# One loop of ticks for the first five stages of an attention and FFN kernel

### Which function is being tuned?

```python
# block 1: auto-correlation attention, 16 heads of 16 channels
Q = linear(layernorm(x), Wq, bq); K = linear(ctx, Wk, bk); V = linear(ctx, Wv, bv)
corr = irfft(rfft(Q) * conj(rfft(K)))                    # over the tokens
corr_mean = corr.mean(channels of the head)
top_w, top_idx = top_k(corr_mean, top_k); top_w = softmax(top_w)
out = sum_i top_w[i] * roll(V, top_idx[i])
x = x + linear(out, Wo, bo)
# block 2: a linear map in the frequency domain, which folds into one 256 x 256 matrix
x = x + real(ifft(fft(layernorm(x)) @ w)) + bias
# block 3: sampling attention: offsets and weights from layernorm(x), values from ctx
off, attw = layernorm(x) @ w_off + b_off, softmax(layernorm(x) @ w_attw + b_attw)
v = ctx @ w_value + b_value
x = x + (samples of v at off, weighted by attw) @ w_out + b_out
# block 4: FFN of 768 hidden channels; weights rounded to 4 bits in blocks, activations to 16 bits
x = x + act_qdq(gated product) @ lpbq_dequant(w_down).T
```

### Which lines change?

The loops of stages 1 to 4 become one loop over ticks t, one sequence per stage and tick: stage 1 from t = 0, the inverse from 32 (S3), the folded FFN from 64 (S4), the sampling projections from 96 (S5). Norms are finished per group of 8 sequences inside the loop, the first one for 4 sequences. Delays are found per group of 8, spread over ticks. Loads of x and context alternate, biases are loaded first and split in a layout of 124 partitions x 16; the Fourier constants are loaded late. Copies of the context ahead of TensorE are dropped. The inverse gets one product per 128 channels: V is swapped by halves on ScalarE, and GpSimd forms the second product and the sum. The three instructions of the Q and K products become one. Fold and weight turns are placed on ticks of the later stages.

```diff
+LN_PARTS = {
+    1: (slice(0, 4), slice(4, 8), slice(8, 16), slice(16, 24), slice(24, B)),
+    2: tuple(slice(g * GRP, (g + 1) * GRP) for g in range(B // GRP)),
+    3: tuple(slice(g * GRP, (g + 1) * GRP) for g in range(B // GRP)),
+    4: (slice(0, 28), slice(28, B)),
+}
+S3, S4, S5 = B, 2 * B, 3 * B
+TICKS = S5 + B + 2 * GRP
+FOLD_TICKS = [48, 50, 52, 54, 57, 59]
+GW_TICKS = list(range(S4 + 6, S4 + 24, 2))
+DEQ_TICKS = [t for t in range(8, 60) for _ in range(1 if t % 8 in (4, 6, 7) or t < 22 or t >= S3 else 2)
+             if not (t < 22 and t % 8 in (4, 6, 7))][:B]
...
         def _(sp):
-            for i in range(8):
+            def load(i):
                 sp.dma_start(x_sb[:, i * XL:(i + 1) * XL, :], xr[:, i * XL:(i + 1) * XL, :]).then_inc(load_x[i], 16)
-            for i in range(8):
                 sp.dma_start(c_sb[:, i * XL:(i + 1) * XL, :], cr[:, i * XL:(i + 1) * XL, :]).then_inc(load_ctx[i], 16)
+
+            load(0)
+            load(1)
             sp.wait_ge(bias_split, 4)
-            sp.dma_start(bias3[:], bpart[:]).then_inc(bias_placed, 16)
+            for k in range(3):
+                sp.dma_start(bias3[k:k + 1, :], bpart[:, k, :]).then_inc(bias_placed, 16)
+            for i in range(2, 8):
+                load(i)
...
             def product_b(b, s):
+                pool.wait_ge(what_done, b // GRP + 1)
+                pool.wait_ge(v_swapped, b + 1)
                 if late(b, 2):
                     pool.wait_ge(inv_done, b - 1)
+                else:
+                    pool.wait_ge(proj_done, B - 1 + b)
                 nc.gpsimd.tensor_tensor(
-                    ab[:, s, 1, :].rearrange("p (h d) -> p h d", h=H),
-                    vhat[:, at(b), :].rearrange("p o (h d) -> p (o h) d", h=H),
+                    mix[:, s, 1, :].rearrange("p (h d) -> p h d", h=H),
+                    vswap[:, s, :].rearrange("p (h d) -> p h d", h=H),
                     what[:, 1, at(b * H, H)].unsqueeze(2).broadcast_to([128, H, DH]),
                     ALU.mult).then_inc(pb_done, 1)
+                pool.wait_ge(pa_done, b + 1)
+                pool.wait_ge(pb_done, b + 1)
+                nc.gpsimd.tensor_tensor(mix[:, s, 0, :], mix[:, s, 0, :], mix[:, s, 1, :], ALU.add).then_inc(mixed, 1)
...
+            def swap_v(b, s):
+                act.wait_ge(v_copied, b + 1)
+                if late(b, 2):
+                    act.wait_ge(pb_done, b - 1)
+                v = vhat[:, b, :]
+                nc.scalar.activation(vswap[0:64, s, :], v[64:128], ACT.Copy)
+                nc.scalar.activation(vswap[64:128, s, :], v[0:64], ACT.Copy).then_inc(v_swapped, 1)
...
             def inverse(b, s):
-                pe.wait_ge(pa_done, b + 1)
-                pe.wait_ge(pb_done, b + 1)
+                pe.wait_ge(mixed, b + 1)
...
                 for c in range(DC):
-                    mm(bank[4 + s][:, c * 128:(c + 1) * 128], ab[:, s, 0, c * 128:(c + 1) * 128], IA, start=True, stop=False)
-                    last = mm(bank[4 + s][:, c * 128:(c + 1) * 128], ab[:, s, 1, c * 128:(c + 1) * 128], IB, start=False, stop=True)
+                    last = mm(bank[s][:, c * 128:(c + 1) * 128], mix[:, s, 0, c * 128:(c + 1) * 128], INV, start=True, stop=True)
                 last.then_inc(inv_done, 1)
...
+            for t in range(TICKS):            # TensorE
+                nth(t, 0, transform)
+                nth(t, 1, project)
+                for k, lag in enumerate((11, 16, 18)):
+                    if 0 <= t - lag < B and (t - lag) % GRP == 0:
+                        roll_pe((t - lag) // GRP, k)
+                nth(t, S3 + 1, inverse)
+                nth(t, S3 + 2, project_out)
+                if t in FOLD_TICKS:
+                    fold_half(FOLD_TICKS.index(t))
+                nth(t, S4, turn2)
+                nth(t, S4 + 1, frequency_ffn)
+                if t in GW_TICKS:
+                    turn_gw(GW_TICKS.index(t))
+                if t >= S5:
+                    tick_pe((t - S5) // GRP, (t - S5) % GRP)
...
             def products(b, s):
...
-                q, k = q_sb[:, s, :], bank[2 + s][:, D:2 * D]
-                V.tensor_tensor(ab[:, s, 0, :], q, k, ALU.mult)
-                V.tensor_tensor(ab[0:64, s, 1, :], q[0:64], k[64:128], ALU.mult)
-                V.tensor_tensor(ab[64:128, s, 1, :], q[64:128], k[0:64], ALU.mult).then_inc(prod_done, 1)
+                k = bank[2 + s][:, D:2 * D]
+                V.tensor_tensor(ab[:, s], qq[:, s], k.unsqueeze(1).broadcast_to([128, 2, D]), ALU.mult).then_inc(prod_done, 1)
...
+            for t in range(TICKS):            # VectorE
+                nth(t, S3, product_a)
+                nth(t, 0, norm0)
+                nth(t, 2, products)
+                nth(t, 3, head_sums)
...
+                for k, lag in enumerate((12, 14, 15)):
+                    if 0 <= t - lag < B and (t - lag) % GRP == 0:
+                        roll_dve((t - lag) // GRP, k)
+                for i in range(B):
+                    if DEQ_TICKS[i] == t:
+                        dequantise(i, i % 2)
+                nth(t, S3 + 3, add_att)
+                nth(t, S3 + 4, moments_of(x1_done))
+                nth(t, S4, norm2)
+                nth(t, S4 + 2, add_freq)
+                nth(t, S4 + 3, moments_of(x2_done))
+                for n, stage in ((2, S3 + 1), (3, S4)):
+                    for lag, step in ((10, ln_variance), (12, ln_finish)):
+                        if 0 <= t - stage - lag < B and (t - stage - lag) % GRP == 0:
+                            step(n, (t - stage - lag) // GRP)
+                if t >= S5:
+                    tick_dve((t - S5) // GRP, (t - S5) % GRP)
```

More of the change, by code:

```diff
@@ L137, in late, with nth, ln_before @@
 def late(b, k):
[L140 to L148, removed]
+    return b >= k
+def nth(t, first, step):
+    if 0 <= t - first < B:
+        step(t - first, (t - first) % 2)
+def ln_before(n, part):
+    return sum(len(LN_PARTS[m]) for m in range(1, n)) + part
 def by_quad(engine, step):
@@ L193, in build @@
         big = sb("big", [128, 7, 128])
-        FWD, SWP, MA, MB, IA, IB, IDN = (big[:, i, :] for i in range(7))
+        FWD, SAME, CROSS, MA, MB, INV, IDN = (big[:, i, :] for i in range(7))
         stats = sb("stats", [128, B, 6])
@@ L283, in build @@
         setup.close()
+        four_place = ExitStack()
+        four = sb("four", [128, 5, DC, D], F32, four_place)
+        four_place.close()
         sab = sb("sab", [128, 2, B * H], F32, lay0)
@@ L472, in _, with rstd_pow @@
             nc.gpsimd.memset(half[:], -0.5).then_inc(half_set, 1)
[L474 to L501, removed]
+            def rstd_pow(n, part):
+                p = LN_PARTS[n][part]
+                pool.wait_ge(half_set, 3)
+                pool.wait_ge(ln_step, 6 * (ln_before(n, part) + 1))
+                nc.gpsimd.tensor_tensor(rstd[:, p], lnt[:, 4, p], half[:, p], ALU.pow).then_inc(pow_done, 1)
+            nc.gpsimd.memset(rstd[:], 1.0).then_inc(half_set, 1)
+            pool.wait_ge(half_set, 2)
+            nc.gpsimd.tensor_tensor(nmr[:], rstd[:], half[:], ALU.pow).then_inc(half_set, 1)
+            for part in range(3):
+                rstd_pow(1, part)
             pool.wait_ge(load_l, 16 * 6)
@@ L537, in tick_pool @@
                     nc.gpsimd.tensor_tensor(part_rows(2), ccx_rows, part_rows(1), ALU.subtract).then_inc(lo_done, 1)
-            pool.wait_ge(wo_done, B)
-            nc.gpsimd.memset(parts[:, :, 3 * SIDES:], 0.0).then_inc(parts_clear, 1)
-            by_group(pool, tick_pool)
+            for t in range(S3, TICKS):
+                nth(t, S3, product_b)
+                for n, stage in ((2, S3), (3, S4)):
+                    if 0 <= t - stage - 12 < B and (t - stage - 12) % GRP == 0:
+                        rstd_pow(n, (t - stage - 12) // GRP)
+                if t == S5:
+                    pool.wait_ge(wo_done, B)
+                    nc.gpsimd.memset(parts[:, :, 3 * SIDES:], 0.0).then_inc(parts_clear, 1)
+                if t >= S5:
+                    tick_pool((t - S5) // GRP, (t - S5) % GRP)
             pool.wait_ge(parts_turned, 2 * (B // GRP))
@@ L585, in _ @@
                         edge(q + 1)
-            rstd_pow(4)
+            for part in range(2):
+                rstd_pow(4, part)
             def widen(t, s, before=0):
@@ L599, in _ @@
                 widen(t, t)
-            with pool.Fori(1, NQ // 2) as i:
-                for u in range(2):
-                    widen(i * 2 + u, u)
+            for t in range(2, NQ):
+                widen(t, t % 2)
             def whole_sigmoid(h):
@@ L618, in _ @@
         def _(act):
+            for i, src in enumerate((bq, bk, bv, bo, bf, bout, bval)):
+                act.dma_start(brow[16 * i:16 * (i + 1), :], src.rearrange("(p n) -> p n", n=16)).then_inc(load_b, 16)
+            for k in range(2):
+                act.dma_start(brow[112 + 4 * k:116 + 4 * k, :], boff.rearrange("(p n k) -> k p n", k=2, n=16)[k],
```

(95 more changed lines are left out.)

292 lines of the change are left out of this document (162 added, 130 removed).

### What does the profiler show before the change?

The page is one execution under the profiler, slowest core; times in us unless marked ns, Lnnn a source line. Parts: engine busy times, 40 slices in busy tenths (PEclk is TensorE's granted clock), DMA queues, the critical chain, the costliest instruction groups (busy, mean ns, idle before and its releaser), DMA issues.

```text
span 1100.6 us, 12951 instructions
## 1 busy us (share of the span) xinstructions
PE 878.7 (80%) x4637; PEld 564.5 (51%) x4637; DVE 707.5 (64%) x1218; ACT 481.6 (44%) x829; POOL 291.4 (26%) x247
## 2 busy tenths in 40 slices
PE   1399998799797987768988888868999899002998
PEld 1277776688574765533444444444444344001887
DVE  4467777544475366545688888875453599897333
ACT  0222232311122434335566666623342999593442
POOL 0300000032303122105677777741000232100000
PEclk9999999999898989865799999998999899555999
DMA  9600000000000000000000000000000233850111
GB/s 320 224 1 1 1 1 1 0 2 1 10 1 1 1 1 1 1 1 1 1 1 1 2 1 1 1 1 1 1 0 1 114 153 153 307 188 0 48 49 57
DMA packets 22844, 45.41 MB, mean 41 GB/s; under 512 B 1713, under 2 KB 18043, under 8 KB 21630
## 3 DMA queue, kind: packets, MB, share of 16 engines
q1 hardware_dynamic: 17558, 38.03, 9.5%
q10 hardware_dynamic: 5224, 6.57, 1.8%
HBM read 27.80 MB, written 16.78 MB: 41 GB/s over the span
## 4 chain that ended last, share of the span: by engine, by line
PE 31%; DVE 14%; POOL 6%; ACT 4%; issue 4%; ACTq 0%; DVEq 0%
PE pair L1229 8%; PE pair L1188 8%; POOL hat L571 4%; PE pair L1111 4%; PE pair L1125 3%; DVE peak L1655 2%; DVE wide L1650 2%; DVE peak L1640 2%; DVE wide L1678 2%; PE pair L1095 2%; PE pair L1087 2%; DVE peak L1683 2%; ACT down_b L760 1%; PE pair L1137 1%; DVE hat L1518 1%
## 5 line engine op out<-in xcount | busy, mean ns | idle before, releaser
L571 POOL TENSOR_TENSOR hat<-hat 128x1024 f32<-128x1024 f32 x62 | 145.6, 2359 | 51.6 <-DVE hat L1518 50.9
L1518 DVE SCALAR_TENSOR_TENSOR hat<-pair,down_a 128x1024 f32<-128x1024 f32 x64 | 78.1, 1220 | 30.3 <-PE pair L1087 25.9
L1095 PE MATMUL pair<-rows,sel 32*128 32x512 bf16 x256 | 77.5, 411 | 21.6 <-ACT down_b L760 16.4
L1213 PE MATMUL pair<-xqs,wuT 128*128 128x512 f32 x192 | 85.7, 608 | 4.7 <-ACT up_stage L805 4.7
L760 ACT ACTIVATE down_b<-pair 128x512 f32<-128x512 f32 x128 | 69.4, 595 | 41.7 <-PE pair L1095 36.8
L1229 PE MATMUL pair<-wdT,hid 128*128 128x256 f32 x384 | 84.6, 384 | 2.9 <-DVE hid L1697 2.9
L1518 DVE SCALAR_TENSOR_TENSOR hat<-pair,down_b 128x1024 f32<-128x1024 f32 x64 | 78.0, 1219 | 11.8 <-PE pair L1087 11.7
L1188 PE MATMUL pair<-xqs,wgT 128*128 128x512 f32 x192 | 84.7, 599 | 0.0
L760 ACT ACTIVATE down_a<-pair 128x512 f32<-128x512 f32 x128 | 69.5, 595 | 33.4 <-PE pair L1095 24.5
L1229 PEld LDWEIGHTS pair<-wdT,hid 128*128 128x128 f32 x384 | 73.9, 193 | 13.5 <-DVE hid L1697 3.2
L1111 PE MATMUL pair<-hat,vz 128*32 128x128 f32 x1056 | 73.3, 286 | 2.8 <-POOL hat L571 2.5
(11 more groups left out here) (207 smaller groups left out, 1837.5 us busy)
## 6 DMA issues: line engine op xcount, KB each, us to landing
up_far<-up_stage SPq DMA_DIRECT2D x24, 512.0 KB, 2.6
ups<-up_far SPq DMA_DIRECT2D x8, 1536.0 KB, 6.7
x_sb<-in_x_dram SPq DMA_DIRECT2D x8, 512.0 KB, 12.2
c_sb<-in_ctx_dram SPq DMA_DIRECT2D x8, 512.0 KB, 17.1
out_dram<-x_sb SPq DMA_DIRECT2D x16, 256.0 KB, 2.1
four<-in_c_four_dram ACTq DMA_DIRECT2D x1, 1280.0 KB, 12.4
deq<-in_L_ffn_w_gate_dram ACTq DMA_DIRECT2D x1, 768.0 KB, 12.6
deq<-in_L_ffn_w_up_dram ACTq DMA_DIRECT2D x1, 768.0 KB, 15.9
```

Source lines behind the costliest of these rows:

```text
L571: nc.gpsimd.tensor_tensor(hat[:, n % RING, :], hat[:, (n - 2) % RING, :], hat[:, n % RING, :], ALU.add).then_inc(summed, 1)
L1095: mm(bank[6 + i], sel[g:g + 32, pp, 1, :], rows[g:g + 32, q, c * 2 + a, :], start=True, stop=True).then_inc(down_mm, 1)
L1213: last = mm(bank[2 + oc], wuT[:, c, oc * 128:(oc + 1) * 128], xqs[:, t % 2, c, :], start=(c == 0), stop=(c == DC - 1))
L1518: V.scalar_tensor_tensor(hat[:, n % RING, :], pair[n % 2][:].rearrange("p i t -> p (i t)"), 0.0, down[n % 2][:].rearrange("p i t -> p (i t ...
```

### What were the times without the change?

| what | us |
|---|---|
| median of 3 runs (lowest, highest) | 1096.43 (1096.19, 1097.53) |
| profiled execution, its own time | 1102.37 |
| its span in the profile | 1100.6 |
| busy in the span: TensorE, VectorE, ScalarE, GpSimd | 878.7, 707.5, 481.6, 291.4 |
| mean granted TensorE clock, share of full speed | 0.91 |

### Faster or slower?

The edit saved 3.1% of the run time.

The changed kernel takes 1064.74 us (median of 4 runs, 1059.88 to 1065.87) against 1096.31 us (1096.17 to 1097.53) for the kernel before on the same chip: ratio 0.9692, 95% interval 0.9668 to 0.9716, that is 31.6 us less. The forecast was 1045 us with a range of 1028 to 1062: the direction was right, the gain of 51 us was not.

A forecast was written before the change was run, and what follows sets the result against it. TensorE was taken to set the pace through the first stages, held back in four stretches: 15 + 18 + 0 + 15 = 48, with filled idle slots about 52 us off 1096.4, giving 1045 us, range 1028 to 1062.

The forecast's parts named there:

- the start: First transform, at 46.72 us held by the biases, was to begin near 31 us after ScalarE's weight copies: about 15 us gained.
- the search for delays: Gap from 193.7 to 220.1 us, where everything waits for the top-4 search, moves into the ticks: about 18 us net gained.
- the two norm barriers: 7.05 and 7.76 us of idle TensorE plus slower products behind: about 20 us, less 5 for weight turns, 15 gained.
- The change of stage: Passing into the inverse stage was to cost about 4 us through the swap of V and two GpSimd operations.
- the work inside the ticks: The top-4 search goes into the ticks; its products, about 4 us of TensorE, stay as a cost.
- the third: Inverse stage, 220.1 to 289.5 us: 1.8 us a sequence plus the fold's 11, 69 us, so no gain.
- the folding of the frequency matrix: Fold work, formerly hidden in the delay gap, was counted at 11 us of the inverse stage.
- The single product per 128 channels: Inverse stage: half the inverse products leave TensorE, an estimated 0.44 us a sequence, 14 us in all.
- The slower rival of the forecast: Serial inverse chain, 3.5 us a sequence, lower clock there and next stage: 45 and 50 us more, about 1140; slower 0.04.

### Why the gain was right in kind and too small

The change puts the first five stages into one loop of ticks. It was forecast to take 51 us off 1096; it took 31.6. The gain comes from three places: the start (23.5 us in the traces), the search for delays, which no longer holds up the next stage (13.0 us), and the two norm barriers (11.8 us). The main cause of the missing 20 us is that the stage of the inverse transform grew from 69.4 to 89.3 us, because helper work stands ahead of the stage's own chain in the in-order queues of VectorE and ScalarE, and to a smaller part of GpSimd. TensorE was idle for 10.8 us in it, where it had never been idle before, and its mean granted clock fell from 1.00 to 0.90, an estimated 8.9 us.

The start was forecast at 15 us and brought 23.5 in the traces: the first transform moved from 46.7 to 23.2 us. The condition was the forecast one, ScalarE's copies of the turned weights, which wait for its own queue of loads. The term was too small because the forecast of 31 us rests on that queue's old end at 28.1 us, and it ended at 19.8. With the loads and biases put back into their old order alone, the kernel took 18.1 us longer, so that this order carries most of it.

The search for delays was forecast at 18 us and brought 13.0 between the first transform and the first inverse. The change of stage cost the 4 us that were counted: the first inverse starts 4.0 us after the first stage runs dry. Of the old gap of 26.4 us TensorE had been busy 21.6, with the delays' products, the fold and the weight turns, so that most of that work moved and did not vanish. The step that was mis-sized is the work inside the ticks, counted at 4 us: from the first transform on the first stage took 156.4 us where it had taken 147.0, 9.4 us more. Its projections had run a steady 4.41 us apart; now they ran 4.40 us apart at first and up to 7.35 later (123.67 to 131.02 us), and TensorE waited seven times, 5.8 us in all and up to 1.97, for VectorE's normalised input. No run isolated this term.

The norm barriers were forecast at 15 us, with the weight turns paid. In the trace the stretch from the end of the inverse stage to the sampling weights is 11.8 us shorter, and with the barriers put back alone (the third and fourth stage 6 ticks later each) the kernel took 15.3 us longer. This step held.

The step that failed is the third, the inverse stage: 1.8 us a sequence plus 11 us for the folding of the frequency matrix, 69 us in all, so no change. The stage took 89.3 us. The rate itself was right: undisturbed sequences ran 1.72 us apart. The sum took TensorE as never idle and at its full clock there, and left out what else stands in the queues. Two causes were shown in times and trace, a third in the trace. Seven pieces of weight rounding and the last delays filled VectorE to 13.4 of 14 us at the stage's start, ahead of the addition that frees TensorE's bank: with the rounding moved to later ticks the stage was 4.9 us shorter and the kernel took 1058.4 us. Three copies of the folded matrix and its parts stood on ScalarE ahead of the next swap of V and waited 2.6 us each for their product: with them one tick later the stage was 7.5 us shorter and the kernel took 1058.7 us. Both together gave a stage of 75.7 us and 1054.6 us. They take back 13.6 of the 19.9 us. Of the 6.3 us left TensorE is idle for 3.4, and its clock of 0.97 is worth an estimated 2.3; nearly all of that is lost right behind the wait of 4.0 us ahead of the first inverse, which no run removed. A power of 1.8 us on GpSimd, between the sum of one sequence and the product of the next, made two more waits; with a cheap product in its place both went and the stage was 3.2 us shorter, though the 3.0 us in the total lie within the intervals. These waits of 1.3 to 1.5 us cost more than themselves in three of five cases: behind one a projection out took 2.04 us instead of 1.13, at the lower granted clock.

The single product per 128 channels was counted as a saving (2.17 to 1.8 us a sequence, 12 us in all), which was to pay for the folding. It saved TensorE's time and gave nothing in the stage: with the old two products, and without swap and sum, the stage was 87.8 us and the kernel took 1060.2 us, no slower than the change. The slower rival of the forecast, swap, product, sum, inverse and copy in series at 3.5 us a sequence, did not come: with two buffers the chain of one sequence runs beside that of the next, and undisturbed sequences ran 1.72 us apart.

The traces differ by 8 us more than the times. Windows of the first 37 us of the sampling products (stretch, length, then busy us and instructions of TensorE, weight loads, VectorE, ScalarE and GpSimd, then the granted clock) show the clock at 0.57 before and 0.82 after. Timed runs of the changed kernel also lie 6 us apart. So the last 5.4 us of the trace's gain are not put down to the change; why the clock differs there stays open. All nine traces of the changed kernel and its variants show 0.81 or 0.82 there, while of the kernel before there is one trace, 6 us slower than its median. The stretch ahead of it, 6.3 us shorter, is no clearer: TensorE was idle 32.9 us in it before and after, and its clock was 0.83 before and 0.89 after. The kernel before:

```profile
503.00:540.00 37.00, 34.57 (x196) 12.36 (x192) 21.94 (x18) 21.19 (x39) 21.49 (x16) 0.57 0.00 1
```

The kernel after:

```profile
468.00:505.00 37.00, 31.85 (x231) 12.11 (x233) 26.64 (x22) 26.03 (x49) 26.95 (x20) 0.82 0.01 1
```

### What carries over to other kernels?

When stages are merged into one loop, count for each tick and engine what stands in its order ahead of the operation that the bottleneck awaits, not the engine's mean load: ScalarE was at 41 of 89 us in this stage and still held TensorE back. A short wait can cost twice, by the wait and by the lower clock behind it. A copy that waits for a long product belongs behind the next chain's operations, one tick after its product, and filler work into ticks in which its engine has room. The start and the barriers paid at least what was forecast of them (18 and 15 us when undone).

### What did the runs show of the hardware?

VectorE's product of V (L1466, two inputs in SBUF) takes 0.41 us alone and 0.72 to 0.86 us in the nine cases in which it begins with 0.4 us or more of a GpSimd product or sum still to run; its mean in the inverse stage was 0.54 us against 0.42 for the same work before. Timeline of the kernel after, first alone, then begun 0.08 us after GpSimd's product (L530):

```profile
203.84 0.41 DVE L1466 TENSOR_TENSOR mix<-vhat,what 128x256 f32<-128x256 f32 x1
...
211.31 0.62 POOL L530 TENSOR_TENSOR mix<-vswap,what 128x256 f32<-128x256 f32 x1 [0.38 <-issue]
211.39 0.82 DVE L1466 TENSOR_TENSOR mix<-vhat,what 128x256 f32<-128x256 f32 x1
```

The Trainium skill, SBUF — State Buffer, section Who interferes with whom, says that a VectorE instruction with two SBUF inputs contends with a GpSimd instruction that reads SBUF, and that the later of the two blocks. The trace agrees in kind: the last row ends at 212.21 us, 0.28 us after GpSimd's product at 211.93, so that most of the work came after it. Where VectorE's product began first it kept its 0.41 to 0.43 us, and GpSimd's sum took 0.77 to 0.92 us instead of 0.72. It is a further cost of the inverse stage, where GpSimd now has twice the instructions.

Behind three waits of TensorE of only 1.46 us products ran at the lower of its two granted clocks, 1.2 instead of 2.4 GHz: in the changed kernel's stretch of 216.5 to 273.0 us the mean was 0.91 with five waits of 1.3 to 1.5 us, in the kernel with fold copies and rounding later 1.00 from 216 us on with waits of 0.7 us and less. It is no fixed rule: that kernel's one wait of 1.46 us, which ended at 214.5 us, was followed by no product at the lower clock, and so were two of the five. The Trainium skill, TensorE: Matmul & The Clock Gate, section What's actually happening, says that the default state is the throttled one and that activity releases it; the traces agree, with 0.57 of full speed in the first 37 us of sampling products behind a stretch in which TensorE had been busy 8.6 of 23 us. The kernel after had been busy 8.8 of 23 us there and had 0.82 in its 37 us, which no run explains.

A power on GpSimd took 1.77 us for 128 x 8 elements and a product of the same shape 0.33 us.
